# Expert results scattered into two sums in memory, in place of six gathered slots a token

## The chip, the cores and the metric

The kernel runs on all eight NeuronCores of one Trainium2 chip, as eight copies of one program that exchange nothing. Cores 0 to 3 work on the first of two sequences and cores 4 to 7 on the second. Each core computes the first three parts of the network for the whole of its sequence (1024 tokens of 512 values) and only the last attention and feed-forward part for its quarter of the tokens. The metric is the time on the device of the slowest core, in microseconds (us).

## The reference, cut to what matters

Two layers, each an attention part multiplied by a feed-forward part of the same normalised input. The change lies in the first layer, whose feed-forward part is a mixture of experts:

```
s      = sigmoid(xf @ Wr.T + br)              # 1024 tokens x 32 experts
idx, w = route(s)                             # 4 of 8 groups, then the 6 best experts of a token
gate   = w / sum(w) * 2.5 at idx, else 0
for e in 32 experts:                          # W1: 256 x 512, W2: 512 x 256
    acc += gate[:, e] * (relu(xf @ W1[e].T) ** 2 @ W2[e].T)
moe    = acc + relu(xf @ Ws1.T) ** 2 @ Ws2.T  # the shared expert, for every token
```

The attention of that layer is linear attention in chunks of 64 tokens (16 heads of 32 channels), with a sigmoid gate and an output projection. Its result times silu(moe) is added to the layer's input x. The second layer follows with softmax attention and a feed-forward part with ternary weights; nothing in it is changed.

## The kernel before

The program is a row of blocks. All engines meet at a barrier at the end of each block. Inside a block each engine runs its own hand-written list of instructions, in the order in which the code issues them, and waits on semaphores. There is no scheduler; what sets the order around the change is the order of the calls in each engine's function.

`layer_norm` writes the normalised tokens, split into a high and a low half of 16 bits, to memory (`rows_scratch`, L108, 2 KB a token). `route_and_shared` computes the routing on VectorE (DVE), and the shared expert on the other engines. Its result stays in the tile `m.acc` (L335). Every expert owns 256 slots (two tiles of 128), and the routing builds for each slot the number of its token (`m.tokens`, L537) and for each token its six slots and gates (`m.slots`, `m.gates`, L539 to L549). Slots beyond an expert's tokens hold token 0. Experts with more than 256 tokens would use further blocks, in a branch that does not run with this input.

`experts` loops over the 32 experts. For expert i:

- SyncE (SP) issues the load of the weights, 1 MB, for expert i+3 (`load`, L600) into a ring of three buffers, waits until the result of expert i is complete, and stores that result, 512 KB, to `y_scratch` (L607). Both stand in one list, so a load waits for the store ahead of it.
- GpSimd (POOL) squares the hidden values (L640) and issues two indirect gathers of 128 token rows (L631) for expert i+4.
- ScalarE (ACT) and DVE split the weights into high and low halves (L660, L715), move the transposed tokens out of PSUM (L666, L722), apply relu and split the squares (L672, L679, L726). Each evicts one half of the result (L685 by ACT, L732 by DVE), both with a constant scale.
- TensorE (PE) turns the tokens (L769), and multiplies up and down with three products for each (L58 to L60).

`linear_attention` projects, forms the state, and multiplies with silu(moe). It runs over eight tiles of 128 tokens. For each tile POOL gathers the six slots of its tokens from `y_scratch` (`fetch`, L932), and DVE adds them one after the other into `m.acc` with their gates (`combine`, L1107, six instructions). POOL's other work in an iteration is the half of the rotation in `sines` (L942), the low half of the output (`low`, L947), and three products that end in x (L951, L956, L958). The state copies of DVE, two in each iteration, are L1074 and L1076.

Of the kernel before, what the change touches and what calls it, by code (L numbers as in the profile page):

```python
# [7 lines left out]
F32 = mybir.dt.float32  # L8
F16 = mybir.dt.float16
# [5 lines left out]
P = 128  # L15
# [23 lines left out]
MORE = K * T // (BS + 1)  # L39
NB_ALL = E + MORE  # L40
# [22 lines left out]
def layer_norm(nc, m, tag):  # L63
# [4 lines left out]
    with ctx:  # L68
# [33 lines left out]
        def _(sp):  # L102
            if first:
                for j in range(NJ):
# [3 lines left out]
                    sp.dma_start(m.rows_dram[j * P:(j + 1) * P], xt[:, j].rearrange("p a d -> p (a d)")  # L108
# [115 lines left out]
def route_and_shared(nc, m):  # L224
# [4 lines left out]
    with ctx:  # L229
# [32 lines left out]
        gates = sb("gates", [P, NJ, K])  # L262
        same = sb("same", [P, NJ, K, E])
# [7 lines left out]
        number = sb("number", [P, MORE])  # L271
        wh = sb("wh", [P, SHARED, WE], F16)
# [7 lines left out]
        masked, placed, paired, listed = sem("masked"), sem("placed"), sem("paired"), sem("listed")  # L280
        w_hi, w_lo = sem("w_hi"), sem("w_lo")
# [5 lines left out]
                  ("to_more", to_more), ("token", token), ("number", number))  # L287
# [3 lines left out]
        def _(sp):  # L291
# [53 lines left out]
        def _(pool):  # L345
            for n in range(NS):
# [76 lines left out]
        def _(dve):  # L423
# [56 lines left out]
            for j in range(NJ):  # L480
# [10 lines left out]
            then(dve.tensor_tensor(gate[:, :, :], s[:, :, :],  # L491
                                   total[:, :].unsqueeze(2).broadcast_to([P, NJ, E]), ALU.mult))
# [29 lines left out]
            for j in range(NJ):  # L522
# [4 lines left out]
                dve.tensor_scalar(onehot_high[:, j], onehot_high[:, j], token[:, j:j + 1], None,  # L527
# [5 lines left out]
            then(dve.tensor_scalar(owners[:, :], owners[:, :], float(E - 1), float(P), ALU.min, ALU.mult))  # L533
            dve.tensor_scalar(m.more_rows[:, :], owners[:, :], token[:, 0:1], None, ALU.add)
# [6 lines left out]
            then(dve.tensor_tensor(same[:, :, :, :], same[:, :, :, :],  # L541
                                   gate[:, :, :].unsqueeze(2).broadcast_to([P, NJ, K, E]), ALU.mult))
# [1497 lines left out]
```

## Time and profile before

| what | us |
|---|---|
| time, median of 3 runs | 819.82 (819.35 to 822.72) |
| time of the profiled execution | 820.87 |
| its span (core 7, the slowest; the cores lie between 801.2 and 819.1) | 819.1 |
| PE busy | 587.9 (72%) |
| DVE busy | 480.5 (59%) |
| ACT busy | 338.2 (41%) |
| POOL busy | 341.1 (42%) |

The span is that of the slowest core, from its first to its last instruction. Busy time leaves out waiting and the issuing of DMAs by SP. The 32 experts take the time from about 103 to 386 us of the span, and linear attention that from 395 to 578 us. One number of the page counts for several stages with different limits, so the rows below are taken by stretches.

### The profile page before, as it was taken

Reading aid. Unit: us, or ns where it says so; the run is one execution under the profiler, and the core shown is the slowest. Engines: PE = TensorE matmul, PEld = TensorE weight load, DVE = VectorE, ACT = ScalarE, POOL = GpSimd, SP = SyncE. Lnnn points to the kernel's source line nnn. Section 1 sums busy time; section 2 is a strip of 40 time slices with the busy share of each in tenths; the row PEclk is TensorE's granted clock in tenths of the full one; section 3 lists DMA queues with packets and bytes.
Section 4 is the critical chain, followed back from the end, with each engine's and each line's share of the span. In section 5 each row is a group of like instructions: output and inputs, shape, how many; then the busy total and the mean of one; then the engine's idle time right before and its main releaser. Section 6 shows DMA issues by size and latency. Waiting matters only on the chain. (4 is left out here: it accounts for less than half of the span.)

```text
span 819.1 us, 11455 instructions; the slowest of 8 cores (801.2 to 819.1 us)
## 1 busy us (share of the span) xinstructions
PE 587.9 (72%) x4397; PEld 362.0 (44%) x4397; DVE 480.5 (59%) x706; ACT 338.2 (41%) x445; POOL 341.1 (42%) x255
## 2 busy tenths in 40 slices
PE   0599239577988787876698989866149164869697
PEld 0475126355655465553345545443126032434343
DVE  5566925456654455543027988886459584957322
ACT  2533026565655454553043445555330130145362
POOL 1143045445565555542511899985416630100000
PEclk9799659799899899999799999997559586989899
DMA  7691055788787798873621444542393264010000
GB/s 223 166 309 64 0 152 114 219 227 260 246 282 247 226 279 258 253 253 120 166 109 51 126 131 143 140 148 85 115 314 124 52 71 63 1 54 2 3 2 28
DMA packets 46397, 119.30 MB, mean 146 GB/s; under 512 B 7136, under 2 KB 10848, under 8 KB 41952
## 3 DMA queue, kind: packets, MB, share of 16 engines
q1 hardware_dynamic: 37376, 89.12, 33.3%
q0 software_dynamic: 8960, 29.37, 16.5%
q8 instruction: 38, 0.62, 0.3%
q14 instruction: 23, 0.19, 0.1%
HBM read 97.46 MB, written 20.48 MB: 144 GB/s over the span
## 5 line engine op out<-in xcount | busy, mean ns | idle before, releaser
L640 POOL TENSOR_TENSOR ex_square<-ex_relu 128x512 f32<-128x512 f32 x32 | 78.8, 2462 | 119.4 <-ACT ex_relu L672 119.4
L715 DVE SCALAR_TENSOR_TENSOR ex_wl<-m_ex_stage,ex_wh 128x2048 f16<-128x2048 f32 x32 | 74.2, 2318 | 71.2 <-ACT ex_wh L660 71.2
L58 PE MATMUL bank<-ex_xT,ex_wh 128*128 128x256 f16 x256 | 76.9, 300 | 50.4 <-DVE ex_wl L715 49.6
L660 ACT ACTIVATE ex_wh<-m_ex_stage 128x2048 f16<-128x2048 f32 x32 | 61.1, 1910 | 56.9 <-DMA m_ex_stage<-in_WE 38.0
L631 POOL DMA_INDIRECT ex_xg<-rows_scratch,m_tokens x64 | 65.6, 1025 | 40.1 <-POOLq L229 26.4
L60 PE MATMUL bank<-ex_xT,ex_wl 128*128 128x256 f16 x256 | 77.2, 301 | 0.0
L59 PE MATMUL bank<-ex_xT,ex_wh 128*128 128x256 f16 x256 | 77.0, 301 | 0.0
L932 POOL DMA_INDIRECT la_parts<-y_scratch,m_slots x48 | 60.9, 1268 | 12.6 <-issue 12.3
L1600 DVE TENSOR_REDUCE m_mx<-bank 128x1 f32<-128x512 f32 (+2 forms) x96 | 48.4, 551 | 18.5 <-PE bank L1702 14.3
L1578 ACT ACTIVATE m_stage<-bank 128x1024 f32<-128x1024 f32 (+3 forms) x64 | 41.1, 650 | 32.9 <-PE bank L1721 16.6
L726 DVE TENSOR_TENSOR ex_hl<-ex_square,ex_hh 128x512 f16<-128x512 f32 x32 | 22.1, 692 | 54.1 <-ACT ex_hh L679 54.1
L58 PEld LDWEIGHTS bank<-ex_xT,ex_wh 128*128 128x128 f16 x256 | 27.4, 107 | 59.3 <-issue 53.4
L769 PE MATMUL bank<-m_ident,ex_xg 128*128 128x128 f16 x512 | 35.7, 225 | 21.4 <-DMA ex_xg<-rows_scratch,m_tokens 21.4
L679 ACT ACTIVATE ex_hh<-ex_square 128x512 f16<-128x512 f32 x32 | 20.2, 630 | 73.4 <-POOL ex_square L640 73.3
L58 PE MATMUL bank<-ex_wh,ex_hh 128*128 128x512 f16 x128 | 49.2, 384 | 0.6 <-DVE ex_hl L726 0.6
L59 PE MATMUL bank<-ex_wl,ex_hh 128*128 128x512 f16 x128 | 48.7, 381 | 0.0
L60 PE MATMUL bank<-ex_wh,ex_hl 128*128 128x512 f16 x128 | 48.5, 379 | 0.0
L769 PEld LDWEIGHTS bank<-m_ident,ex_xg 128*128 128x128 f16 x512 | 32.5, 101 | 29.0 <-DMA ex_xg<-rows_scratch,m_tokens 22.1
L58 PE MATMUL bank<-m_la_parts,m_xhl 128*128 128x512 f16 x96 | 37.5, 390 | 10.1 <-issue 10.1
L942 POOL TENSOR_TENSOR la_t<-la_a,la_sin 128x512 f32<-128x512 f32 x16 | 27.0, 1707 | 34.9 <-DVE la_a L1042 34.9
L1107 DVE SCALAR_TENSOR_TENSOR m_acc<-la_parts,m_gates,m_acc 128x512 f32<-128x512 f32 x48 | 37.0, 771 | 1.4
L1720 PE MATMUL bank<-m_qs,m_ks 128*128 128x448 f16 (+7 forms) x128 | 30.6, 307 | 10.0 <-DMA m_qs<-m_scratch 10.0
(282 smaller groups left out, 1533.5 us busy)
## 6 DMA issues: line engine op xcount, KB each, us to landing
m_ex_stage<-in_WE SPq DMA_DIRECT2D x34, 1024.0 KB, 8.7
y_scratch<-ex_y SPq DMA_DIRECT2D x32, 512.0 KB, 6.0
la_side<-in_w1T SPq DMA_DIRECT2D x8, 512.0 KB, 8.0
la_side<-in_w2T SPq DMA_DIRECT2D x8, 512.0 KB, 6.3
m_stage<-in_w1T SPq DMA_DIRECT2D x4, 1024.0 KB, 16.4
m_stage<-in_w2T SPq DMA_DIRECT2D x4, 1024.0 KB, 17.3
m_x<-in_x SPq DMA_DIRECT2D x8, 256.0 KB, 6.0
rows_scratch<-ln_xt SPq DMA_DIRECT2D x8, 256.0 KB, 2.1
```

The costliest lines, as they stand in the source:

```text
L58: pe.matmul(out, w_hi, x_hi, start=start, stop=False, **kw)
L59: pe.matmul(out, w_hi, x_lo, start=False, stop=False, **kw)
L60: return pe.matmul(out, w_lo, x_hi, start=False, stop=stop, **kw)
L631: pool.indirect_dma_start(xg[:, t % XR, :], None, m.rows_dram, bass.IndirectOffsetOnAxis(ap=m.tokens[:, at:at + 1], axis=0)).then_inc(gath ...
L640: pool.tensor_tensor(square[:, i % 2, :], relu[:, i % 2, :], relu[:, i % 2, :], ALU.mult).then_inc(squared, 1)
L660: act.activation(wh[:, i % WR, :], stage[:, i % SR, :], ACT.Copy, scale=WS).then_inc(w_hi, 1)
L715: dve.scalar_tensor_tensor(wl[:, i % WR, :], stage[:, i % SR, :], WS, wh[:, i % WR, :], ALU.mult, ALU.subtract).then_inc(w_lo, 1)
L769: mm = pe.transpose(to[:, a, c, :], xg[:, t % XR, at:at + P], m.ident16[:, :])
L932: pool.indirect_dma_start(parts[:, j % 2 * K + k, :], None, m.y_dram, bass.IndirectOffsetOnAxis(ap=m.slots[:, j, k:k + 1], axis=0)).then_i ...
L1107: dve.scalar_tensor_tensor(m.acc[:, j, :], parts[:, j % 2 * K + k, :], m.gates[:, j, k:k + 1], m.acc[:, j, :], ALU.mult, ALU.add).then_inc ...
L1578: act.activation(pexp[:, u % 2, :, 0:n].rearrange("p (s h) n -> p s h n", s=2), m.bank[:, at:at + 2, 0:2 * n].rearrange("p s (h n) -> p s ...
L1600: dve.tensor_reduce(to, m.bank[:, max_bank(u), 0:n], AX.X, ALU.max).then_inc(max_done, 1)
```

## The change

Routing no longer computes slots and gates for each token. The gates of a token (32 values, 128 bytes) are stored behind its row in `rows_scratch`, so a gathered row grows from 2048 to 2176 bytes. For each slot it computes a place, the token's row or, for an empty slot, a spare row of its own. At the end of that block SP also stores the gates, clears one sum in memory and fills the other with the shared expert's result.

In `experts` DVE takes the gate of each slot out of the gathered row, and ACT and DVE evict the result with this gate as the scale. SP no longer stores results. POOL scatters each half with an indirect DMA that adds to the sum in memory: the first half goes to `sum_dram[0]`, the second to `sum_dram[1]`. A scatter waits for the one before it into the same sum. In `linear_attention` SP loads both sums, 256 KB for each tile and sum, and one DVE addition joins them.

```diff
 @block.sync                                   # route_and_shared, at the end
+            sp.wait_ge(gate_done, 1)
+            sp.dma_start(m.rows_dram[:, D:RW].rearrange("(j p) e -> p j e", p=P), gate[:, :, :]
+                         ).then_inc(stores, 16)
+            sp.wait_ge(zero_set, 1)
+            sp.dma_start(m.sum_dram[1].rearrange("(j p) d -> p j d", p=P),
+                         zeros[:, :].unsqueeze(1).broadcast_to([P, NJ + 1, D])).then_inc(stores, 16)
+            sp.dma_start(m.sum_dram[0][T:T + P], zeros[:, :]).then_inc(stores, 16)
+            sp.wait_ge(y_done, NJ)
+            sp.dma_start(m.sum_dram[0][0:T].rearrange("(j p) d -> p j d", p=P), m.acc[:, :, :]).then_inc(stores, 16)
+            sp.wait_ge(stores, 64)
...
 # route_and_shared, DVE, its last instructions
+            dve.tensor_tensor(m.owner_is[:, :, :], kinds[:, :].unsqueeze(1).broadcast_to([P, MORE, E]),
+                              owners[:, :].unsqueeze(2).broadcast_to([P, MORE, E]), ALU.is_equal)
...
             dve.wait_ge(listed, 1)
-            dve.tensor_copy(m.tokens[:, :], m.bank[:, LOGIT, 0:TILES])
-            then(dve.tensor_tensor(same[:, :, :, :], slot[:, :, :].unsqueeze(2).broadcast_to([P, NJ, K, E]),
-                                   top[:, :, 0:K].unsqueeze(3).broadcast_to([P, NJ, K, E]), ALU.is_equal))
...
+            dve.tensor_scalar(m.tokens[:, :], m.bank[:, LOGIT, 0:TILES], 1.0, -1.0, ALU.max, ALU.add)
+            dve.tensor_scalar(listed_at[:, :], m.bank[:, LOGIT, 0:TILES], -1.0, None, ALU.add)
+            then(dve.tensor_scalar(empty[:, :], m.bank[:, LOGIT, 0:TILES], 0.0, spare[:, 0:1], ALU.is_equal, ALU.mult))
+            dve.tensor_tensor(m.places[:, :], empty[:, :], listed_at[:, :], ALU.add)
...
 # experts, SP
                 if not further and i + SR < n:
                     load(i + SR)
-                for half in range(BT):
-                    sp.wait_ge(y_done[half], i + 1)
-                sp.dma_start(y_dram[i * BS:(i + 1) * BS].rearrange("(h p) d -> p h d", p=P),
-                             y[:, i % 2]).then_inc(stored[i % 2], 16)
...
 # experts, POOL
+            def add_results(i):
+                for half in range(BT):
+                    at = blocks[i] * BT + half
+                    pool.wait_ge(y_done[half], i + 1)
+                    if i:
+                        pool.wait_ge(summed[half], 16 * i)
+                    pool.indirect_dma_start(m.sum_dram[half], bass.IndirectOffsetOnAxis(ap=m.places[:, at:at + 1], axis=0),
+                                            y[:, i % 2, half, :], None, compute_op=ALU.add).then_inc(summed[half], 16)
...
                 if i + AHEAD < n:
                     gather(i + AHEAD)
+                if i:
+                    add_results(i - 1)
+            add_results(n - 1)
...
 # experts, ACT (DVE alike, with its half and summed[1])
                 act.wait_ge(down_done, i + 1)
+                act.wait_ge(gate_read, i * BT + 1)
                 if i >= 2:
-                    act.wait_ge(stored[i % 2], 16 * (i // 2))
+                    act.wait_ge(summed[0], 16 * (i - 1))
                 act.activation(y[:, i % 2, 0, :], m.bank[:, DOWN + i % 2 * BT, :], ACT.Copy,
-                               scale=1.0 / (WS * HS)).then_inc(y_done[0], 1)
+                               scale=gate[:, i * BT % XR:i * BT % XR + 1]).then_inc(y_done[0], 1)
...
 # experts, DVE, once for each tile of 128 slots (two for each expert)
+                        dve.tensor_scalar(gate[:, t % XR:t % XR + 1], of, 1.0 / (WS * HS), None, ALU.mult
+                                      ).then_inc(gate_read, 1)
...
 # linear_attention, SP, ahead of the loads of side; POOL's fetch is gone
+            for j in range(NJ):
+                for to, of in ((m.acc, m.sum_dram[0]), (other, m.sum_dram[1])):
+                    sp.dma_start(to[:, j, :], of[j * P:(j + 1) * P]).then_inc(sum_loaded[j], 16)
...
 # linear_attention, DVE, combine(j)
-                dve.wait_ge(part_loaded[j % 2], 16 * K * (j // 2 + 1))
-                for k in range(K):
-                    if k:
-                        dve.wait_ge(added, K * j + k)
-                    dve.scalar_tensor_tensor(m.acc[:, j, :], parts[:, j % 2 * K + k, :], m.gates[:, j, k:k + 1],
-                                             m.acc[:, j, :], ALU.mult, ALU.add).then_inc(added, 1)
+                dve.wait_ge(sum_loaded[j], 32)
+                dve.tensor_tensor(m.acc[:, j, :], m.acc[:, j, :], other[:, j, :], ALU.add).then_inc(added, 1)
```

On POOL, in the loop over the experts, before (`ex_xg` is the tile of gathered tokens, `ex_square` the squared hidden values; words in brackets are the semaphores waited for):

```order
L631 DMA ex_xg<-rows_scratch,m_tokens 128x1024 x8
L640 TENSOR_TENSOR ex_square<-ex_relu 128x512 [waits ex_relu_done]
L631 DMA ex_xg<-rows_scratch,m_tokens 128x1024 [waits ex_turned] x2
L640 TENSOR_TENSOR ex_square<-ex_relu 128x512 [waits ex_relu_done]
L631 DMA ex_xg<-rows_scratch,m_tokens 128x1024 [waits ex_turned] x2
L640 TENSOR_TENSOR ex_square<-ex_relu 128x512 [waits ex_lo_done,ex_hi_done,ex_relu_done]
```

And now, at the same place:

```order
L641 DMA ex_xg<-rows_scratch,m_tokens 128x544 [waits ex_gate_read,ex_turned] x2
L651 DMA sum_scratch<-ex_y,m_places 1152x512 [waits ex_y_done0]
L651 DMA sum_scratch<-ex_y,m_places 1152x512 [waits ex_y_done1]
L659 TENSOR_TENSOR ex_square<-ex_relu 128x512 [waits ex_lo_done,ex_hi_done,ex_relu_done]
L641 DMA ex_xg<-rows_scratch,m_tokens 128x544 [waits ex_gate_read,ex_turned] x2
L651 DMA sum_scratch<-ex_y,m_places 1152x512 [waits ex_summed0,ex_y_done0]
L651 DMA sum_scratch<-ex_y,m_places 1152x512 [waits ex_summed1,ex_y_done1]
L659 TENSOR_TENSOR ex_square<-ex_relu 128x512 [waits ex_lo_done,ex_hi_done,ex_relu_done]
```

Two scatters stand between the gathers of one expert and the square of the next, and each waits for the result and for the scatter before it. On SP, the same loop before, from the last weights of linear attention on:

```order
L304 DMA m_la_parts<-in_o0 128x4x512
L229 UNCONDITIONAL_BRANCH
L594 UNCONDITIONAL_BRANCH
L600 DMA m_ex_stage<-in_WE 128x2048
L607 DMA y_scratch<-ex_y 128x2x512
```

And now:

```order
L313 DMA m_la_parts<-in_o 128x4x512
L317 DMA rows_scratch<-rt_gate 128x8x32 [waits rt_gate_done]
L320 DMA sum_scratch<-rt_zeros 128x9x512 [waits rt_zero_set]
L322 DMA sum_scratch<-rt_zeros 128x512
L324 DMA sum_scratch<-m_acc 128x8x512 [waits rt_y_done]
L232 UNCONDITIONAL_BRANCH [waits rt_stores]
L609 UNCONDITIONAL_BRANCH [waits barrier_Pool_Activation_PE_DVE_SP_release]
L615 DMA m_ex_stage<-in_WE 128x2048 [waits ex_w_lo,ex_w_hi] x29
```

Before, a load and a store took turns 29 times; now the 29 loads follow one another and wait only for the split of the weights that held their buffer. The four stores ahead of the barrier are new.

## Rows read from the trace of the kernel before

**Rows 1.** Busy us of each engine, with clock, DMA share and GB/s: two stretches.

```profile
core 7: us, PE busy (x) PEld busy (x) DVE busy (x) ACT busy (x) POOL busy (x), PEclk, DMA share, GB/s
163.50:363.40 199.90, 163.32 (x1262) 113.31 (x1260) 109.72 (x101) 111.42 (x124) 108.25 (x71) 0.93 0.83 253
395.40:448.40 53.00, 51.24 (x250) 24.95 (x250) 17.75 (x24) 16.23 (x21) 17.68 (x16) 0.97 0.41 123
```

**Rows 2.** Waits of 163.5 to 363.4: who for whom, total, times, longest.

```profile
PE bank L58 <- DVE ex_wl L715: 35.7, 18, 4.5
ACT ex_wh L660 <- DMA m_ex_stage<-in_WE: 28.5, 17, 4.2
```

**Rows 3.** Timeline of SP in the experts: start, length, queue, line, transfer.

```profile
134.24 0.37 SPq L607 DMA_DIRECT2D y_scratch<-ex_y  x1
...
208.35 0.37 SPq L607 DMA_DIRECT2D y_scratch<-ex_y  x1
208.81 0.42 SPq L600 DMA_DIRECT2D m_ex_stage<-in_WE  x1
215.43 0.37 SPq L607 DMA_DIRECT2D y_scratch<-ex_y  x1
...
372.15 14.28 SPq L607 DMA_DIRECT2D y_scratch<-ex_y  x4
```

**Rows 4.** DMA in 163.5 to 363.4: packets, MB, share; issues, KB, us to landing.

```profile
q1 hardware_dynamic: 9981, 37.74, 47.9%
q0 software_dynamic: 3839, 12.58, 34.8%
...
m_ex_stage<-in_WE SPq DMA_DIRECT2D x24, 1024.0 KB, 8.3
...
ex_xg<-rows_scratch,m_tokens POOLq DMA_INDIRECT x47, 5.8
```

**Rows 5.** The same of 17 to 30 us, where the token rows are stored.

```profile
q1 hardware_dynamic: 1177, 2.20, 44.8%
```

**Rows 6.** The same of 489 to 500 us, gathers of linear attention.

```profile
q0 software_dynamic: 337, 1.11, 37.5%
```

**Rows 7.** Groups of the page: POOL's square; count, busy, mean ns, idle before, releaser.

```profile
L640 POOL TENSOR_TENSOR ex_square<-ex_relu 128x512 f32<-128x512 f32 x32 | 78.8, 2462 | 119.4 <-ACT ex_relu L672 119.4
```

**Rows 8.** Timeline of POOL and DVE within one expert.

```profile
214.77 0.95 POOL L631 DMA_INDIRECT ex_xg<-rows_scratch,m_tokens  x1 [0.27 <-issue]
...
210.18 2.29 DVE L715 SCALAR_TENSOR_TENSOR ex_wl<-m_ex_stage,ex_wh 128x2048 f16<-128x2048 f32 x1 [1.31 <-ACT ex_wh L660]
```

**Rows 9.** Timeline of the end of the routing block, ACT and DVE.

```profile
83.34 0.60 ACT L335 ACTIVATE m_acc<-bank 128x512 f32<-128x512 f32 x1 [1.99 <-PE bank L60]
...
94.04 0.92 DVE L530 TENSOR_TENSOR rt_owner<-rt_upto,rt_number 128x736 f32<-128x736 f32 x1
...
96.36 0.26 DVE L537 CAST m_tokens<-bank 128x110 uint32<-128x110 f32 x1
...
102.36 0.18 DVE L549 TENSOR_SCALAR m_more_slots<-rt_top 128x48 uint32<-128x48 f32 x1
```

**Rows 10.** Timeline of DVE: first state copy of tiles 2, 3 and 7.

```profile
464.65 0.68 DVE L1074 TENSOR_TENSOR la_S<-bank,la_mask 128x512 f32<-128x512 f32 x1
...
480.88 0.68 DVE L1074 TENSOR_TENSOR la_S<-bank,la_mask 128x512 f32<-128x512 f32 x1
...
554.41 0.66 DVE L1074 TENSOR_TENSOR la_S<-bank,la_mask 128x512 f32<-128x512 f32 x1
```

**Rows 11.** Timeline of PE and POOL in tile 4: a wait, a first gather.

```profile
489.47 0.39 PE L58 MATMUL bank<-m_la_parts,la_aoh 128*128 128x512 f16 x1 [2.77 <-POOL la_aol L947]
...
489.57 1.79 POOL L932 DMA_INDIRECT la_parts<-y_scratch,m_slots  x1 [0.15 <-issue]
```

**Rows 12.** Timeline of the end of linear attention, DVE and POOL.

```profile
565.23 5.67 DVE L1107 SCALAR_TENSOR_TENSOR m_acc<-la_parts,m_gates,m_acc 128x512 f32<-128x512 f32 x6
...
576.77 1.26 POOL L958 TENSOR_TENSOR m_x<-m_x,la_s 128x512 f32<-128x512 f32 x1
```

More of the change, by code:

```diff
@@ L261, in route_and_shared @@
         owners = sb("owners", [P, MORE])
-        gates = sb("gates", [P, NJ, K])
-        same = sb("same", [P, NJ, K, E])
+        empty = sb("empty", [P, TILES])
+        listed_at = sb("listed_at", [P, TILES])
+        zeros = sb("zeros", [P, D])
         tri = sb("tri", [P, P], F16)
@@ L652, in _ @@
                     gather(i + AHEAD)
+                if i:
+                    add_results(i - 1)
+            add_results(n - 1)
+            for half in range(BT):
+                pool.wait_ge(summed[half], 16 * n)
         @block.scalar
@@ L722, in evacuate, with gates @@
                 dve.tensor_copy(*turned_tile(i, 1)).then_inc(evacuated[1], 1)
+            def gates(i):
+                for half in range(BT):
+                    t = i * BT + half
+                    dve.wait_ge(gathered[t % XR], 16 * (t // XR + 1))
+                    if t >= XR and half == 0:
+                        dve.wait_ge(y_done[0], (t - XR) // BT + 1)
+                    of = xg[:, t % XR, D:RW]
+                    if further:
+                        if t:
+                            dve.wait_ge(gate_read, t)
+                        dve.tensor_tensor(picked[:, t % XR, :], of, m.owner_is[:, blocks[i] - E, :], ALU.mult
+                                          ).then_inc(gate_picked, 1)
+                        dve.wait_ge(gate_picked, 2 * t + 1)
+                        dve.tensor_reduce(gate[:, t % XR:t % XR + 1], picked[:, t % XR, :], AX.X, ALU.add
+                                          ).then_inc(gate_picked, 1)
+                        dve.wait_ge(gate_picked, 2 * t + 2)
+                        of = gate[:, t % XR:t % XR + 1]
+                    else:
+                        of = of[:, blocks[i]:blocks[i] + 1]
+                    dve.tensor_scalar(gate[:, t % XR:t % XR + 1], of, 1.0 / (WS * HS), None, ALU.mult
+                                      ).then_inc(gate_read, 1)
             def low(i):
@@ L885, in linear_attention @@
         ones_set = m.sem("la_ones")
-        part_loaded = [m.sem(f"la_part_loaded{i}") for i in range(2)]
+        sum_loaded = [m.sem(f"la_sum_loaded{j}") for j in range(NJ)]
         added = m.sem("la_added")
@@ L926, in _ @@
         def _(pool):
-            def fetch(j):
-                if j >= 2:
-                    pool.wait_ge(added, K * (j - 1))
-                for k in range(K):
-                    pool.indirect_dma_start(parts[:, j % 2 * K + k, :], None, m.y_dram,
-                                            bass.IndirectOffsetOnAxis(ap=m.slots[:, j, k:k + 1], axis=0)
-                                            ).then_inc(part_loaded[j % 2], 16)
             def sines(j):
@@ L969, in _ @@
                     low(j - 1)
-                if j and j + 1 < NB:
-                    fetch(j + 1)
                 if j >= 2:
@@ L1966, in constants @@
     c["number"] = every(np.arange(MORE))
+    c["token_next"] = c["token"] + 1
+    c["spare"] = np.arange(T + 1, T + P + 1, dtype=f)[:, None]
+    c["kinds"] = every(np.arange(E))
     c["block_mask"] = np.kron(np.eye(HG, dtype=f), np.ones((DK, DK), f))
```

95 lines of the change are left out of this document (35 added, 60 removed).

## The prediction

> **What bounds the kernel now.** I read the busy time by stretches first, then the waits of the stretch that the change touches most, then SP's timeline and the DMA shares there, and last the timelines at the block ends and in linear attention.
>
> In the experts no engine is full. PE is busy 163 of 200 us, DVE and ACT 110 and 111, POOL 108, while the DMA engines are at 0.83 with 253 GB/s [rows 1]. PE waits 35.7 us for the low half of the weights, and ACT, which splits them first, waits 28.5 us for their load [rows 2]. So the wait that ends last is often the weight load. SP shows why: a load goes out 0.46 us after a store (208.35, 208.81) and only then, one per result [rows 3], and lands after 8.3 us [rows 4]. An expert takes (372.15 - 134.24) / 28 = 8.50 us over the 28 intervals between the store at 134.24 and that at 372.15 [rows 3].
>
> What the DMA engines do for one expert, over 24 experts in 199.9 us [rows 4]: hardware queue 47.9% x 199.9 / 24 = 3.99 us (weights and result), software queue 34.8% x 199.9 / 24 = 2.90 us (two gathers). That is 6.9 us of 8.33, so the engines have 1.4 us to spare for each expert.
>
> Linear attention begins PE-bound: 51.2 of 53 us busy [rows 1]. A tile takes 480.88 - 464.65 = 16.2 us there. From 480.88 on, four tiles take 73.5 us, 18.4 each [rows 10]: PE waits 2.77 us for POOL's low half, which stands behind POOL's older work, and POOL goes on at once to six more gathers [rows 11].
>
> **The change, part by part.** The sum is made against the profiled execution (820.87 us, span 819.1); it stands 1.05 us above the median, so I subtract from and add to 819.8.
>
> *End of the routing.* After the token list (96.36) DVE worked until 102.54 on slots and gates. That goes. New are one comparison of 128x736, like the 0.92 us row at 94.04, and three more operations like the 0.26 us one at 96.36 [rows 9]: 0.92 + 3 x 0.26 = 1.7 us. The end moves from 102.54 - 96.36 = 6.2 to about 2.0 us: -4.2. The new stores ahead of the barrier are 4.6 MB. An ordinary store costs 44.8% x 13 / 2.20 = 2.65 us of all engines for 1 MB [rows 5], so 12 us; all but the 2.1 MB of the shared result can go before 84, and that one, ready at 83.94 [rows 9], needs 5.6 us and a landing and is in by about 92. It is hidden under DVE until about 98; without that cover it would cost at most its own 5.6 us.
>
> *Order of the weight loads.* The split of a weight buffer on DVE ends at 210.18 + 2.29 = 212.47 [rows 8], 4.1 us after the store at 208.35. The load into it went out two stores later, after 2 x 8.5 + 0.46 = 17.5 us; now it may go at 4.1, some 13 us earlier. SP has nothing else in its list. If the DMA engines had room, the 28.5 us of waiting over 24 experts, 1.2 us each, would go.
>
> *DMA work of an expert.* The result's store, 0.52 MB at 2.65 = 1.39 us, goes, which leaves 3.99 - 1.39 = 2.60 for the weights. Gathered rows grow by 2176/2048: 2.90 x 1.0625 = 3.08. New are two adding scatters of 0.26 MB. No row shows one. Below: as an ordinary store, 0.69 each, 1.39 for both [rows 5]; by the gathers of linear attention (37.5% x 11 / 1.11 = 3.72 us for 1 MB) 0.98 each [rows 6]; as a gather in this stage, 1.45 each [rows 4]. Above: 2.90 each, since an addition has to fetch the old row and write the new one, so twice a gather. It can't be below the store, which moves the same bytes one way. I take 2.1 each, one and a half gathers: the nearest row is the gather in this stage, random rows through the same queue, and there is one transfer of rows more. Sum: 2.60 + 3.08 + 4.2 = 9.9 us. That is over 8.5, so the transfers become the bound, the earlier weight loads only fill the queue, and an expert takes 9.9 us: (9.9 - 8.5) x 28 = +39 us. The ends are 7.1 (both at store price, then POOL's 7.4 below holds) and 11.5 us.
>
> A page puts the price lower. The gathers of 256 KB land after 5.8 us in the median [rows 4]. The Trainium skill, DMA: Bandwidth & Descriptors, "Anatomy of one DMA — SWDGE (gpsimd) path", fits 2.0 us plus bytes over 436 GB/s for such a transfer, 2.6 us; by it a scatter would fill the engines for 0.6 us and an expert would stay below its present time. The trace disagrees for gathers, so I don't follow it.
>
> *Waits and engines in the experts.* POOL gets two more issues for each expert. One issue is 0.95 + 0.27 = 1.22 us [rows 8]; a square 2.46 [rows 7]: 2.46 + 4 x 1.22 = 7.4 us, below 8.5. Behind a waiting scatter stand the next square and the gathers for four experts on; ACT, DVE and PE wait for the square. A scatter waits for the one an expert earlier: that has landed if landing takes less than an expert's time less 1.2 us. With a gather's 5.8 us it has; in an engine queue that is full it may just not have. I cost it at nothing beside 9.9, and price it as a rival. DVE gets two small operations for each expert, like the 0.18 us one at 102.36 [rows 9], on top of 110 us in 200: hidden by its idle time.
>
> *End of the experts.* Two issues of 1.22 us and the landing of an adding scatter stand where one store stood: +3 us.
>
> *Linear attention.* POOL loses six issues in a tile, 1.2 to 2.1 us each [rows 8, 11], nearly 10 us; DVE loses five of six additions, 5.67 down to about 0.7 us [rows 12]. POOL and DVE are then below PE, and PE's own 16.2 us are the floor: 73.5 - 4 x 16.2 = -8.7 us. In the last tile (554.41 to 578.03) the six additions at 565.23 stand ahead of the last products: -5 us, and the addition for the tile before holds up the state copy at 554.41: -3. Together -17. The sums' loads, 4.2 MB, go ahead of the side loads; the first addition is due 40 us later, with DMA at 0.41 in this stretch [rows 1]. Bounds: -9 (only the floor gain) to -20.
>
> Sum: -4.2 + 39 + 3 - 17 = +21, so 841 us.
>
> **The rivals.**
>
> *Cheap scatters, weights early (faster).* If an adding scatter costs the engines what a store or a quiet gather does, 0.69 to 0.98, an expert needs 7.1 to 7.6 us of transfers and POOL 7.4. At 7.6: (7.6 - 8.5) x 28 = -25; with -4, +3 and -17 that is 777 us. For it speaks the wait for weights, which would go; against it that the gathers of this stage cost 1.45 each, not 0.98.
>
> *Scatter like a gather.* 2.60 + 3.08 + 2.90 = 8.6 us, with some idle time left 8.9: +11, and in all 819.8 + 11 - 18 = 813 us.
>
> *Scatter as two gathers, or landing in a chain (slower still).* At 11.5 us an expert costs +84: 886 us. The same time comes from the chain: POOL holds each scatter until the former one into the same sum has landed. From about 7 us of landing on this sets the pace; at 10 us of landing plus a 1.2 us issue an expert takes 11.2 us. The place is POOL's list, where the next square stands behind it.
>
> The Trainium skill, in the same page under "Rules for kernel authors", says that an accumulating DMA reads its destination and writes it later, and wants the earlier one's semaphore waited for. The kernel does wait; no row of the kernel before shows such a transfer. By it this rival is more likely than the cheap one.
>
> *Linear attention doesn't follow.* If another wait keeps a tile at 18 us, the gain there is 5 to 8 us, and each case above ends some 10 us later.
>
> **How the numbers follow.** A third (0.33) for my forecast, 1.5 gathers, 830 to 855 us; 0.25 for a scatter like a gather; 0.13 for cheap scatters; 0.22 for two gathers or the chain; 0.07 for the last one deciding, near 830. What a measurement of this kernel can tell from no change is about 0.5%, 4 us. Faster: the cheap case and most of the gather-like one, 0.33. Within 0.5%: the seam between 813 and 830, 0.07. Slower: 0.60. The range leaves out a tenth below, in the cheap case, and a tenth above: 785 to 895 us, with the 830 to 855 of the likeliest case beside it.
>
> **What would show it.** In the profile after: weight loads that no longer follow stores, and a wait of ACT for them that is gone or caused by full engines. DMA share in the experts near 0.95, with the software queue over 60%, if I am right; near 0.8 at a shorter expert if scatters are cheap. The time between two squares is the test: 9.9 us by me, 7.6 or 8.9 by the faster rivals, over 11 by the slower; in the chain's case POOL waits ahead of its scatters for one of them to land, with idle DMA engines. State copies 16.2 us apart in linear attention, and the routing's end 4 us earlier. I am wrong in the main term if DMA engines are idle a good part of the experts.

## The result and the profile after

The changed kernel takes 846.2 us (median of 4, 844.1 to 865.0) against 821.3 us (819.4 to 823.8) for the kernel before on the same chip: a ratio of 1.029, 95% interval 1.024 to 1.034. It is slower by 25 us. The 865.0 is left out of the ratio, since the cores of one die ran at a lower clock in it; without it the median is 844.7.

First the page of the profile after (slowest core, core 0): DMA share in tenths of 40 slices, the queues, and POOL's groups with count, busy, mean ns, idle before and releaser.

```profile
span 842.6 us, 11601 instructions; the slowest of 8 cores (827.8 to 842.6 us)
DMA  7696368989999989998659013112096156010000
q1 hardware_dynamic: 34800, 81.40, 33.5%
q0 software_dynamic: 14336, 34.61, 22.9%
L651 POOL DMA_INDIRECT sum_scratch<-ex_y,m_places x64 | 122.1, 1908 | 74.8 <-DMA sum_scratch<-ex_y,m_places 51.6
L641 POOL DMA_INDIRECT ex_xg<-rows_scratch,m_tokens x64 | 65.4, 1022 | 37.3 <-POOLq L232 22.1
L659 POOL TENSOR_TENSOR ex_square<-ex_relu 128x512 f32<-128x512 f32 x32 | 54.0, 1688 | 13.1 <-ACT ex_relu L696 13.1
```

The profile of before was of core 7, so what follows is core 7 of after too (span 842.1 us, before 819.1). The squares of the 32 experts (count, ns min/median/max, first and last start), before and then after:

```profile
L640 POOL TENSOR_TENSOR ex_square<-ex_relu x32: 1034/2656/3178, 124.5 to 380.0; 128x512 f32<-128x512 f32 x32
```

```profile
L659 POOL TENSOR_TENSOR ex_square<-ex_relu x32: 1033/1607/2656, 119.3 to 411.3; 128x512 f32<-128x512 f32 x32
```

31 intervals grow from 255.5 us (8.24 each) to 292.0 (9.42 each). "Per expert" below always means this quotient, on the core named (of each run the slowest); in the changed kernel the eight cores lie between 9.33 and 9.62, so a difference of 0.1 or 0.2 says little. The windows row of after that answers to [rows 1] (PE, PEld, DVE, ACT, POOL, then clock, DMA share and GB/s), then its queues, as in [rows 4], and its waits, as in [rows 2]:

```profile
155.70:375.00 219.30, 151.10 (x1153) 98.98 (x1154) 106.53 (x141) 105.32 (x117) 154.18 (x113) 0.96 0.98 218
```

```profile
q0 software_dynamic: 9913, 23.90, 62.6%
q1 hardware_dynamic: 3265, 23.81, 35.4%
```

```profile
ACT ex_hh L703 <- POOL ex_square L659: 117.7, 23, 8.0
DVE ex_hl L774 <- ACT ex_hh L703: 94.3, 23, 6.8
...
POOL sum_scratch L651 <- DMA sum_scratch<-ex_y,m_places: 43.4, 19, 4.1
```

The reader is to see three things. The DMA engines went from 0.83 to 0.98 and yet move less, 218 GB/s for 253. ACT's wait for a weight load [rows 2] is gone from the list. And POOL no longer waits for another engine: before, it waited 79.9 us for ACT's relu, and ACT 59.0 us for POOL's square. Now ACT waits 117.7 us for the square and DVE 94.3 behind ACT, while POOL waits only for former scatters to land, 43.8 us in all. POOL's 154.2 us busy, these 43.8 and 21.4 us of idle time put down to issue are the whole 219.3 us.

The end of the experts, before and then after (start, length, in brackets the idle time before and its releaser):

```profile
380.02 1.04 POOL L640 TENSOR_TENSOR ex_square<-ex_relu 128x512 f32<-128x512 f32 x1 [2.85 <-ACT ex_relu L672]
393.93 0.11 POOL L960 MEMSET la_v<- 128x8 f32 x1 [12.87 <-issue]
```

```profile
411.29 1.66 POOL L659 TENSOR_TENSOR ex_square<-ex_relu 128x512 f32<-128x512 f32 x1
...
419.97 1.56 POOL L651 DMA_INDIRECT sum_scratch<-ex_y,m_places  x1 [1.91 <-ACT ex_y L710]
422.32 1.56 POOL L651 DMA_INDIRECT sum_scratch<-ex_y,m_places  x1 [0.79 <-DMA sum_scratch<-ex_y,m_places]
436.81 0.11 POOL L977 MEMSET la_v<- 128x8 f32 x1 [12.92 <-issue]
```

The memset is the first work of linear attention. From the last square to it took 13.9 us and takes 25.5. And linear attention after, which answers to [rows 10, 12]: first state copies of tiles 2, 3, 4 and 7, and POOL's last addition.

```profile
504.41 0.69 DVE L1087 TENSOR_TENSOR la_S<-bank,la_mask 128x512 f32<-128x512 f32 x1 [3.86 <-PE bank L1198]
520.71 0.69 DVE L1087 TENSOR_TENSOR la_S<-bank,la_mask 128x512 f32<-128x512 f32 x1 [3.86 <-PE bank L1198]
537.02 0.69 DVE L1087 TENSOR_TENSOR la_S<-bank,la_mask 128x512 f32<-128x512 f32 x1 [3.04 <-PE bank L1198]
...
583.33 0.69 DVE L1087 TENSOR_TENSOR la_S<-bank,la_mask 128x512 f32<-128x512 f32 x1 [0.44 <-PE bank L1198]
604.29 1.26 POOL L975 TENSOR_TENSOR m_x<-m_x,la_s 128x512 f32<-128x512 f32 x1
```

A tile takes 16.3 us up to the copy at 569.62; the last interval is 13.7. From the memset to the end of the last addition: 578.03 - 393.93 = 184.1 us before, 605.55 - 436.81 = 168.7 after.

So on core 7 the 23.0 us of longer span come from: up to the first square -5.2, the squares +36.5, the experts' end +11.6, linear attention -15.4, what follows it -4.5.

### The profile page after: what moved, and what is told of

Its sections match the earlier page's. It is cut to its first block and busy times, and to the rows that moved or that the text cites. A ratio compares the mean times of both kernels' runs of the same rounds, so it can differ in the third digit from the quotient of the medians.

```text
span 842.6 us, 11601 instructions; the slowest of 8 cores (827.8 to 842.6 us)
## 1 busy us (share of the span) xinstructions
PE 594.8 (71%) x4397; PEld 359.0 (43%) x4397; DVE 450.8 (54%) x727; ACT 338.6 (40%) x445; POOL 369.7 (44%) x272
## 3 DMA queue, kind: packets, MB, share of 16 engines
q0 software_dynamic: 14336, 34.61, 22.9%
## 5 line engine op out<-in xcount | busy, mean ns | idle before, releaser
L651 POOL DMA_INDIRECT sum_scratch<-ex_y,m_places x64 | 122.1, 1908 | 74.8 <-DMA sum_scratch<-ex_y,m_places 51.6
L60 PE MATMUL bank<-ex_xT,ex_wh 128*128 128x256 f16 x256 | 73.2, 286 | 36.0 <-DVE ex_wl L740 36.0
L60 PE MATMUL bank<-ex_wh,ex_hh 128*128 128x512 f16 x128 | 54.5, 426 | 45.6 <-DVE ex_hl L774 44.9
L62 PE MATMUL bank<-ex_xT,ex_wl 128*128 128x256 f16 x256 | 73.3, 286 | 0.0
L61 PE MATMUL bank<-ex_xT,ex_wh 128*128 128x256 f16 x256 | 73.1, 286 | 0.0
L659 POOL TENSOR_TENSOR ex_square<-ex_relu 128x512 f32<-128x512 f32 x32 | 54.0, 1688 | 13.1 <-ACT ex_relu L696 13.1
L62 PE MATMUL bank<-ex_wh,ex_hl 128*128 128x512 f16 x128 | 54.2, 423 | 0.0
L61 PE MATMUL bank<-ex_wl,ex_hh 128*128 128x512 f16 x128 | 53.9, 421 | 0.0
L60 PEld LDWEIGHTS bank<-ex_wh,ex_hh 128*128 128x128 f16 x128 | 13.4, 105 | 66.9 <-DVE ex_hl L774 51.8
L1600 POOL TENSOR_TENSOR tf_hl<-tf_h,tf_hh 128x256 f16<-128x256 f32 x16 | 12.1, 753 | 58.3 <-ACT tf_hh L1573 58.2
```

Of the source, the lines that this page charges most:

```text
L60: pe.matmul(out, w_hi, x_hi, start=start, stop=False, **kw)
L61: pe.matmul(out, w_hi, x_lo, start=False, stop=False, **kw)
L62: return pe.matmul(out, w_lo, x_hi, start=False, stop=stop, **kw)
L651: pool.indirect_dma_start(m.sum_dram[half], bass.IndirectOffsetOnAxis(ap=m.places[:, at:at + 1], axis=0), y[:, i % 2, half, :], None, comp ...
L659: pool.tensor_tensor(square[:, i % 2, :], relu[:, i % 2, :], relu[:, i % 2, :], ALU.mult).then_inc(squared, 1)
```

## The experiments

Theory 1: the DMA engines set the pace, and the addition is the dear part of a scatter. Theory 2: POOL sets it, holding each scatter until the former one into the same sum has landed. Each kernel is compared with the kernel before on its own chip; the changed kernel's ratio to hold against is 1.029. The first two expectations give the changed kernel 9.9 us per expert; by the squares it is 9.4.

**Plain scatters.** In the changed kernel:

```diff
-   y[:, i % 2, half, :], None, compute_op=ALU.add)
+   y[:, i % 2, half, :], None)
```

> The changed kernel (846.2 us, one expert in 9.9 us, DMA share 0.96 in the experts), with scatters that write their rows instead of adding them; so the sums are not the reference's. Theory 1, the DMA engines set the pace and the addition is the dear part of a scatter, as the forecast priced it (2.1 us of all engines each, of which a plain one would need a gather's 1.45): the expert falls by 1.3 us to about 8.6, and the whole to 846 - 31 x 1.3 = about 806 us. Theory 2, the pace is set by POOL, which holds each scatter until the former one into its sum has landed, and landing is mostly the time in a queue: the expert stays at 9.9 us within 0.3, since the wait for the landing stands as before, and the kernel stays within 10 us of 846.

**Four sums.** In the changed kernel (the waits before the writes of y and at the end follow):

```diff
-   if i: pool.wait_ge(summed[half], 16 * i)
-   pool.indirect_dma_start(m.sum_dram[half], ...)
+   to = i % 2 * BT + half
+   if i >= 2: pool.wait_ge(summed[to], 16 * (i // 2))
+   pool.indirect_dma_start(m.sum_dram[to], ...)
```

> The changed kernel with four sums, two for even experts and two for odd ones, so that a scatter waits for the scatter two experts ago instead of one; the two further sums are zeroed at the routing's start and not loaded by linear attention, which leaves half of the experts' results out. Theory 1, full DMA engines: nothing to gain, the expert stays at 9.9 us (9.6 to 10.0), POOL's waits move to other places, 840 to 850 us. Theory 2, the chain of landings: POOL's 49.6 us of waits for landings over 22 experts, 2.3 us each, go, the expert falls to 7.6 to 8.5 us, and the kernel to 846 - 31 x 1.9 = about 790 us (775 to 803).

**No scatters.** `add_results` issues nothing, and the waits for it go.

> The changed kernel without its scatters, so that the experts' results are left out of the sums; all else, the gates and the loads of the sums included, stays. Theory 1: the DMA engines keep 3.5 us of weights and 3.1 us or less of gathers, 6.6 us per expert; then PE (159 us of 219 for 22 experts, 7.2 each) is the bound, an expert takes 7.2 to 7.6 us, and the kernel 846 - 31 x 2.5 - 3 = about 765 us. So the scatters cost 80 us in all. Theory 2 expects the same time, since chain and traffic go together; the run gives the floor to which the other two are held. If the time stayed above 8.5 us per expert, neither would hold: something else in the changed kernel, the gates on DVE or the gathers, would set the pace.

Measured: plain scatters 806.4 us, ratio 0.990 (0.986 to 0.994), 8.34 us per expert. Four sums 840.7 us, 1.033 (1.028 to 1.038), 9.38. No scatters 756.4 us, 0.930 (0.925 to 0.934), 6.93. For each the windows row, and then a wait or queue row. First plain scatters (core 6; the last fence is its page's queue, over the whole span of 798.1 us):

```profile
150.00:350.00 200.00, 153.73 (x1220) 103.96 (x1220) 108.81 (x142) 106.77 (x118) 132.44 (x116) 0.98 0.78 251
```

```profile
POOL sum_scratch L651 <- DMA sum_scratch<-ex_y,m_places: 44.1, 18, 3.2
```

```profile
q0 software_dynamic: 10240, 34.61, 12.6%
```

Four sums (core 1), with its waits and its issues (count, median us to landing):

```profile
155.00:375.00 220.00, 160.70 (x1164) 107.70 (x1164) 117.14 (x142) 107.37 (x117) 178.50 (x114) 0.88 0.98 219
```

```profile
PE bank L826 <- DMA ex_xg<-rows_scratch,m_tokens: 37.6, 16, 5.2
DVE ex_y L786 <- DMA sum_scratch<-ex_y,m_places: 34.9, 11, 8.5
```

```profile
ex_xg<-rows_scratch,m_tokens POOLq DMA_INDIRECT x46, 13.9
sum_scratch<-ex_y,m_places POOLq DMA_INDIRECT x46, 16.7
```

No scatters (core 4): its queues from 150 to 310 us, then its page's, over the whole span of 753.7 us:

```profile
q1 hardware_dynamic: 3286, 23.91, 51.0%
q0 software_dynamic: 3683, 12.82, 32.3%
```

```profile
q0 software_dynamic: 5120, 17.83, 9.8%
```

Without the addition the kernel is 1% faster than before, so the addition is all of the loss of 0.029. It is not all that the scatters cost: of the 0.099 in ratio between 1.029 and 0.930, the addition has 0.039 and the plain scatters with their waits 0.060. The software queue's time over the whole program prices them: 22.9% of 842.6 = 193.0 us with adding scatters (page after), 12.6% of 798.1 = 100.6 with plain ones, 9.8% of 753.7 = 73.9 with none. By difference an adding scatter takes (193.0 - 73.9) / 64 = 1.86 us of all engines, a plain one (100.6 - 73.9) / 64 = 0.42. But the gathers don't cost the same in all three. The packets tell them apart, since a gather's are of 4352 bytes: over the whole program a gather takes 1.23 us with adding scatters (core 0), 0.90 with plain ones, 1.15 with none, and a scatter's own packets take 1.76 us adding and 0.65 plain. So an adding scatter costs nearly three times a plain one. Its row goes alone, in 128 packets of 2 KB; a plain scatter has 64 packets of 4 KB. That is the 14336 against 10240 packets for the same 34.61 MB, so whatever the addition fetches is not in the MB.

Four sums took POOL's wait for landings away and gave nothing in the whole time: PE then waits for gathers that land after 13.9 us and DVE for scatters that land after 16.7. That is theory 1. But plain scatters leave the engines at 0.78 and POOL still waits 44.1 us for landings; that is theory 2. Each run uncovered the other limit.

**Both, half the weights, and fewer gathered rows.**

The first has both edits above.

> Both single changes at once: plain scatters (rows written, not added) and four sums, so that a scatter waits for the one two experts ago; the sums are not the reference's. Plain scatters alone gave 8.34 us per expert (core 6) with the DMA engines at 0.78 and POOL waiting 44 us in 24 experts for a scatter to land; four sums alone gave 9.4 with the engines at 0.98. Theory: two limits stand close together, the engines' work (9.4) and the landing chain (8.3), and each run took away one. Then both together give 6.9 us of PE and DVE, 7.0 to 7.4 in all, ratio to the kernel before about 0.95, 775 to 785 us. Rival: POOL's own list with four issues per expert sets 8.3 us; then this kernel stays at the 0.99 of plain scatters alone.

In the changed kernel, from the sixth expert on (27 of the 32 loads; the expectation says the seventh):

```diff
-   sp.dma_start(stage[:, i % SR, :], m.d["WE"][blocks[i]])
+   sp.dma_start(stage[:, i % SR, 0:WE // 2], m.d["WE"][blocks[i]][:, 0:WE // 2])
```

> The changed kernel, whose weight loads from the seventh expert on bring only the first half of each row (0.5 MB instead of 1); the second half keeps the weights of an earlier expert, so the outputs are not the reference's. Engines' theory: 1 MB of weights takes 3.5 us of all engines in the trace of after, not the 2.60 of the forecast; half of it gives back 1.75 (by the forecast's price 1.3) of 9.4 to 9.9 us per expert, 7.9 to 8.6 us, until the chain of landings holds; in all 846 - 26 x 1.4 = about 810 us, ratio to before 0.985 (0.97 to 1.00). Rival, the chain of POOL's landings sets the pace and its time is latency: an expert stays over 9.2 us, ratio over 1.02.

In the changed kernel, from the fifth expert on (the places of empty slots lie above T):

```diff
-   bass.IndirectOffsetOnAxis(ap=m.tokens[:, at:at + 1], axis=0)
+   bass.IndirectOffsetOnAxis(ap=m.places[:, at:at + 1], axis=0), bounds_check=T - 1, oob_is_err=False
```

> The changed kernel; gathers from the fifth expert on leave out the rows of empty slots (a quarter: 192 of 256 slots are filled on average), by an index over a bound. Computes the whole reference. Engines' theory: gathers take 2.2 us of all engines per expert, a quarter of it is 0.55, so an expert falls from 9.4 to 8.9, and the kernel by 27 x 0.55 = 15 us, ratio to before 1.01. Rival: a skipped row costs the queue as much as a moved one, no change, 1.03.

Measured: both 793.3 us, 0.971 (0.970 to 0.973), 8.09 us per expert. Half the weights 824.9 us, 1.010 (1.009 to 1.012), 8.80. Fewer rows 842.3 us, 1.033 (1.030 to 1.035), 9.30. All three miss their main expectation; the fewer rows came out as the rival had it, the other two between expectation and rival. Both edits at once, core 6, the windows row and POOL's groups (count, busy, mean ns, idle before):

```profile
150.00:330.00 180.00, 142.15 (x1130) 95.91 (x1128) 102.38 (x131) 100.15 (x110) 156.87 (x107) 0.98 0.87 254
```

```profile
L656 POOL DMA_INDIRECT sum_scratch<-ex_y,m_places x43 | 92.7, 2156 | 13.1 <-issue 13.1
L645 POOL DMA_INDIRECT ex_xg<-rows_scratch,m_tokens x42 | 41.2, 981 | 9.8 <-issue 9.8
L664 POOL TENSOR_TENSOR ex_square<-ex_relu 128x512 f32<-128x512 f32 x22 | 23.2, 1052 | 0.5
```

POOL's busy 156.9 and 23.4 idle make the 180 us: a third limit, POOL's own list. Its scatters take 2.16 us to issue where a gather takes 0.98. But this list has two lengths in one run. On cores 0, 2, 4 and 6 an expert takes 8.09 us; on cores 1, 3, 5 and 7 it takes 7.40 to 7.53, a scatter 1.11 us and a square 2.13 (core 1), and POOL also waits for ACT. The last section comes back to that. Fewer gathered rows (core 3):

```profile
155.00:375.00 220.00, 151.12 (x1170) 99.78 (x1171) 106.17 (x139) 104.65 (x117) 153.86 (x114) 0.97 0.85 205
```

```profile
POOL sum_scratch L654 <- DMA sum_scratch<-ex_y,m_places: 43.8, 17, 4.7
```

The engines fell from 0.98 to 0.85 and the expert went from 9.42 to 9.30 only: with idle engines POOL waits as long as before for its landings. So the full engines of the changed kernel were not its only limit. With half the weights (core 6) the landing wait fell to 20.0 us:

```profile
150.00:360.00 210.00, 153.90 (x1213) 103.25 (x1214) 110.66 (x148) 111.55 (x122) 167.47 (x117) 0.98 0.91 181
```

```profile
POOL sum_scratch L654 <- DMA sum_scratch<-ex_y,m_places: 20.0, 14, 2.2
```

and POOL's 167.5 busy us, these 20 and 22 of idle time put down to issue are again the whole stretch, as in the changed kernel.

**Crossing them.** Four sums with fewer gathered rows; the square on DVE in two kernels; and one part of the change undone.

> Four sums and gathers without the rows of empty slots, together; linear attention loads two of the four sums, which leaves half of the experts' results out. Each alone gave nothing (1.033 and 1.033 of the kernel before): four sums left the engines at 0.98, the skipped rows left them at 0.85 with POOL waiting 44 us for landings. Theory, two limits at about 9.3 us each, the engines' work and the chain of landings: taking both away uncovers the next, work of 8.9 us, or POOL's list of 8.5; an expert takes 8.6 to 9.0 us, 13 to 20 us less in all, ratio 1.010 to 1.017. Rival: the adding scatters themselves run at 9.3 us per expert in their queue, whatever else moves; then it stays at 1.03.

The square moves from POOL's list to DVE's, between the split and the low half (`pool.tensor_tensor(square...)` becomes `dve.tensor_tensor(square...)`), once on the kernel with four sums and plain scatters:

> Four sums and plain scatters (ratio 0.971, 8.1 us per expert, POOL busy 157 of 180 us and issuing for the rest, no wait for a landing), and the square on DVE instead of POOL; the sums are not the reference's. Theory, POOL's list of four issues and a square is the third limit: it loses 1.05 to 1.2 us per expert, DVE gains 0.7 on 102 of 180; an expert takes 7.1 to 7.3 us, and the ratio falls to about 0.94. Rival: the issues wait for room in their queue, so what POOL loses is waited for at the next scatter; then it stays within 0.005 of 0.971.

and once on the changed kernel:

> The changed kernel with the square on DVE instead of POOL and nothing else. Computes the whole reference. Engines' and chain's theory: POOL's waits for landings (2.3 us per expert) grow by what its list loses (1.7), no change, 9.3 to 9.4 us per expert, ratio 1.025 to 1.033. Rival, POOL's list sets the pace also here, as the row of squares directly behind scatters in its timeline would have it: 1.2 to 1.7 us less per expert, ratio under 0.99.

SP's list in the changed kernel, after each load:

```diff
+   for half in range(BT):
+       sp.wait_ge(y_done[half], i + 1)
```

> The changed kernel with one of its parts undone: SP waits for both results of an expert before the next weight load, as when the stores stood in its list. Computes the whole reference. Forecast: the earlier loads only fill a queue that is the bound, so undoing them gives the same time within 5 us, ratio 1.025 to 1.04. Rival: with late loads ACT waits for weights again (28.5 us in 24 experts before) on top of POOL's chain; then 1 us more per expert, 30 us more, ratio about 1.065.

Measured: four sums with fewer rows 824.9 us, 1.005 (1.001 to 1.009), 8.66 us per expert. Square on DVE with four plain sums 782.7 us, 0.952 (0.943 to 0.961), 7.55. Square on DVE in the changed kernel 837.6 us, 1.019 (1.009 to 1.030), 8.99. Late loads 851.8 us, 1.035 (1.025 to 1.045), 9.43.

Four sums with fewer rows (core 1: windows, POOL's scatters), and the square on DVE with four plain sums (core 3: windows):

```profile
150.00:360.00 210.00, 154.69 (x1224) 103.73 (x1224) 111.58 (x148) 111.77 (x122) 186.84 (x118) 0.98 1.00 226
```

```profile
L659 POOL DMA_INDIRECT sum_scratch<-ex_y,m_places x48 | 114.9, 2394 | 12.9 <-issue 8.1 <-PE bank L829 4.8
```

```profile
150.00:330.00 180.00, 152.16 (x1174) 106.28 (x1172) 123.17 (x166) 108.25 (x119) 135.51 (x92) 0.92 0.94 272
```

Two edits that each gave 0.1 us per expert or less on the slowest core, and nothing in the ratio, gave 0.7 together, a little more than expected in the ratio. That shows two limits at one height, 9.3 to 9.4: each edit took one away and left the other. What is uncovered is POOL's list at 8.66, with POOL busy 187 of 210 us. The engines are at 1.00 in this row too, but they are not what holds it: all eight cores take 8.66 us, with DMA shares from 0.93 to 1.00, and POOL waits for no landing. That such a list is a limit of its own the square shows with plain scatters: taken off it, 8.09 became 7.55, though not the 7.1 to 7.3 expected. Only the cores with the longer list gained; all eight then lie between 7.43 and 7.60, where the others had been before. Why not lower is not shown; the engines are then at 0.94. In the changed kernel itself the same step gave 0.4 us per expert, where none was expected, though POOL's wait for landings grew (core 2):

```profile
POOL sum_scratch L651 <- DMA sum_scratch<-ex_y,m_places: 56.7, 22, 7.2
```

The end of the experts took 28.9 us there instead of 25, which ate 4 of the 13 us. The ratio's interval reaches from clearly better than 1.029 to no change, so in the whole time that stays open. The late loads changed nothing that can be told: the earlier weight loads were worth nothing in the changed kernel.

**The kernel before with early loads.** SP issues each weight load two experts earlier in its list:

```diff
+   for i in range(2): load(i + SR)
    for i in range(n):
-       if not further and i + SR < n: load(i + SR)
+       if not further and i + SR + 2 < n: load(i + SR + 2)
        ... waits for y, stores it
```

> The kernel before (821.3 us) with one thing changed: SP issues each weight load two experts earlier in its list, ahead of two result stores, as soon as the buffer is free. Computes the whole reference. Theory 1, the loads come late because they stand behind the stores while the engines have 1.4 us to spare per expert: ACT's 28.5 us of waits in 24 experts shrink to under 8, the expert falls from 8.3 to about 7.3 to 7.5 us, and the kernel to about 795 us (785 to 805). Rival, the engines at a share of 0.83 are already what sets the pace, with bursts: the expert stays above 8.1 us, the kernel within 6 us of 821, and the DMA share stays near 0.83 to 0.87.

And with the gathers' skipped rows on top:

> The kernel before with the early weight loads (ratio 0.985, 7.6 us per expert with the DMA engines at 0.96 on the slowest core), and gathers that leave out the rows of empty slots from the fifth expert on; three small operations more on DVE in the routing. Computes the whole reference. Engines' theory: gathers take 2.4 us of all engines per expert there, a quarter is 0.6, but PE's and DVE's floor is 6.9 (the kernel without scatters), so an expert falls to about 7.1, 14 us less, ratio 0.967 to before, about 790 us. Rival: bursts and waits other than the engines' work set the 7.6; then it stays at 0.98.

Measured: 801.3 us, 0.985 (0.978 to 0.991), 7.57 us per expert; and 787.8 us, 0.966 (0.963 to 0.968), 6.90. The windows rows, early loads (core 7) and both (core 2):

```profile
155.00:330.00 175.00, 146.56 (x1182) 102.15 (x1180) 105.64 (x94) 104.33 (x115) 98.87 (x68) 0.96 0.96 271
```

```profile
150.00:320.00 170.00, 154.28 (x1277) 109.68 (x1278) 113.50 (x103) 112.38 (x125) 110.31 (x74) 0.99 0.91 284
```

Both compute the whole reference, and each beats both kernels. Late weight loads held the kernel before, as the prediction read from SP's list. Once they are gone the engines are at 0.96 with 271 GB/s, and here, where POOL has no scatters, the skipped rows pay at once: 0.7 us per expert, down to 6.90 with PE busy 154 of 170 us. In the changed kernel the same edit paid nothing.

## Why the prediction was right, and where it was not

841 us were predicted with 830 to 855 beside it, 846.2 measured. By its steps:

*Routing end, -4.2:* first square 5.2 us earlier. Right in kind. The shared result's store lands 7.8 us after 83.42, before the first gather.

*Experts, +39:* 9.9 us per expert predicted, 9.42 on core 7 (9.44 on core 0), and 8.24 instead of 8.50 before, over 31 intervals; +36.5 in all. That this is near +39 is partly luck: the growth is 1.18 us and not 1.4, but over 31 intervals and not 28. The 9.42 lies as near to the 8.9 of the rival "scatter like a gather" as to 9.9. And in the 9.9 two terms were off and cancelled in part. Weights: 2.60 predicted, 35.4% x 9.42 = 3.33 measured. Software queue: 3.08 + 4.2 = 7.3 predicted, 62.6% x 9.42 = 5.90 measured. By its packets in this stretch a scatter takes 1.83 us, 2.1 predicted: nearly right. A gather takes 1.24, 1.54 predicted. The mistake, as I read these numbers, is one: a queue's share was taken for work that stays the same. Weights go in packets of 8192 bytes and stores in packets of 2048, so the trace tells them apart. In the kernel before, 1 MB of weights took 2.51 us of all engines and 1 MB of stores 2.57, beside the gathers, close to the 2.65 of [rows 5]; so the 2.60 was a right reading of that kernel. With nothing changed there but earlier loads, 1 MB of weights took 3.42 us, and the stores still 2.57; in the changed kernel it took 3.25, and 2.91 with late loads. So the earlier loads, counted only as filling a queue, were themselves dearer in engine time, while the gathers beside them became cheaper (1.44 to 1.23 us each). Why is not shown.

*"Waits and engines in the experts: nothing beside 9.9".* This step failed, though it did not move the time. The landing chain and POOL's list were to be covered by the engines. They were not: the chain holds 9.3 with the engines at 0.85, and POOL's list is 8.66 where 7.4 was predicted. The signs promised for full engines came (share 0.98, software queue 62.6%), and so did that of the chain, POOL waiting for landings (43.4 us), but without the idle engines that were to go with it; both held at once. A square fell from 2.46 to 1.69 us, and a scatter's issue is 1.91, 2.2 with the idle time before it, instead of 1.22. The earlier loads were rightly expected to give nothing in this kernel.

*End of the experts, +3:* +11.6, the term missed by most. The DMA rows of after (core 7) from 420 to 440 us, in slices of half a microsecond:

```profile
DMA  9600998879895000000000000810328519698959
...
sum_scratch<-ex_y,m_places POOLq DMA_INDIRECT x2, 4.7
```

After the last y (to 419.6 us) come the last scatters; the second, issued at 422.32, has landed by about 427, and then the block's end takes some 10 us, six of them without any transfer. Before, the last y ends near 386, its store has landed at 389.25, and the memset follows 4.7 us after that. The prediction counted the issues and the landing against a store. From the last square to the memset the kernel without scatters has 15.6 us and that with plain ones 18.6, so of the 25.5 some 10 are the scatters', 7 of them the addition's. Why the block's end is longer after its landing is not shown.

*Linear attention, -17:* -15.4. The floor came as predicted: 16.3 us per tile. The four intervals from the fourth tile's copy to the last tile's take 583.33 - 520.71 = 62.6 us, not 73.5. That is -10.9, for -8.7 and the -3 of the last state copy, which lies in the same stretch: the first three stand at 16.3, and the last, 13.7, is below the floor. The last tile gave 1.4 us (23.6 to 22.2) instead of 5: there POOL now waits 3.5 us for ACT at its low half (596.65), and its last products follow that. 2.7 us came at the second tile and 0.4 before it, neither in the sum. *What follows,* -4.5, was not in the sum. 3.9 of it is the gap behind POOL's last addition until it begins the next block, 5.6 us before and 1.8 after; why, no run tells.

*The rivals.* The cheap scatter (777 us) would have needed 0.69 to 0.98 us; a plain one costs 0.65, and it is the addition that takes this one out of the range. But even with plain scatters the kernel takes 806 us, since POOL's chain and list hold an expert at 8.34, against the 7.6 that this rival gave. The Trainium skill's rule in DMA: Bandwidth & Descriptors, "Rules for kernel authors", that an accumulating transfer reads its destination and writes it later, agrees with the 1.1 us more of engine time that an adding scatter shows; the reading itself stands in no row. The wait that the rule asks for is the 43.4 us of POOL.

## What to carry to other kernels

Adding in the DMA is not free addition: here it took nearly three times the engine time of a plain scatter, and the wait between two into one sum stood on an engine that others wait for. When an edit that must help does nothing, look for a second limit at the same height and cross two edits; and do not take a queue's share in one kernel for the work that it will have in another. Before moving work onto a busy resource, ask whether the kernel's list order alone leaves it idle: two loads moved ahead of the stores gave 1.5% with no other edit.

## What the hardware showed that was not expected

POOL's DMA issues are longer when one of DVE's splits, which have two operands in SBUF, is already running as they begin. In the changed kernel (core 0), POOL and then DVE:

```profile
140.63 3.71 POOL L651 DMA_INDIRECT sum_scratch<-ex_y,m_places  x1 [0.30 <-issue]
144.64 1.85 POOL L651 DMA_INDIRECT sum_scratch<-ex_y,m_places  x1 [0.30 <-issue]
145.94 1.63 POOL L659 TENSOR_TENSOR ex_square<-ex_relu 128x512 f32<-128x512 f32 x1
...
150.33 1.63 POOL L651 DMA_INDIRECT sum_scratch<-ex_y,m_places  x1 [0.30 <-issue]
```

```profile
140.56 2.28 DVE L786 SCALAR_TENSOR_TENSOR m_la_parts<-m_la_parts 128x2048 f16<-128x2048 f32 x1
142.75 2.29 DVE L740 SCALAR_TENSOR_TENSOR ex_wl<-m_ex_stage,ex_wh 128x2048 f16<-128x2048 f32 x1
```

The scatter that starts beside one of DVE's two-operand splits takes 2.1 us more than the undisturbed 1.6. It is so for all 44 scatters of this core from 155.7 to 375 us: 13 began more than 0.05 us into a split and took the rest of it and 1.45 to 1.50 us more; the other 31 took 1.57 to 1.63 us, also where a split began during them. Where both begin within 0.05 us of each other it goes either way (1.62 us here, 3.77 on core 7). With plain scatters (core 6, 150 to 350 us) it is 0.99 to 1.01 us for 30, and the rest of the split and 0.86 to 0.88 for 17. No run moved the split alone. The Trainium skill, SBUF — State Buffer, "Who interferes with whom", states that a DVE instruction with two inputs in SBUF contends with a GpSimd instruction that reads SBUF; these rows agree, if an issue is such an instruction, which no run shows by itself. It would explain why POOL's list is 8.66 us and not 7.4: which instruction stands beside the splits changes with every reordering. It also goes with the two lengths of the list with both edits: on core 6 the splits fall on the scatters (2.16 us in the mean, the square 1.05), on core 1 on the squares (2.13, the scatter 1.11). With the square gone from POOL it is the gathers that are long, 1.86 us in the mean, and the scatters short, 1.15.

An adding scatter's issue is longer than a plain one's too: 1.6 us at least against 1.0. But the square at 145.94 begins 0.55 us before the scatter ahead of it ends at 146.49, so not all of that is time that POOL's list loses.
